# Score weights through four PSUM banks, with the waits for their last copies moved

### Which function is being tuned?

```python
x = features.reshape(b, c, h, s, w, s)                      # s = 4
reduce_feats = x.mean((3, 5)).reshape(b, c, hw).transpose(0, 2, 1)
unf = x.transpose(0, 1, 2, 4, 3, 5).reshape(b, c, hw, n).transpose(0, 2, 3, 1)
q = _ln(reduce_feats, ln_q_w, ln_q_b) @ Wq.T
kv = _ln(unf, ln_kv_w, ln_kv_b) @ Wkv.T
# q, k, v are split into 8 heads of 32 channels
attn = softmax(einsum('bhpd,bhpnd->bhpn', q * scale, k), axis=-1)
aggre = einsum('bhpn,bhpnd->bhpd', attn, v)
return reduce_feats + aggre @ proj_w.T + proj_b
```

### What was edited?

A fourth bank, number 3, joins the turn, and each group waits for the copy of the group four before it; group 3, the first in bank 3, waits for VectorE's copy of the stacked queries that lay there. The banks of the last groups shift with it: groups 4, 5, 6 and 7 now lie in banks 0, 1, 6 and 3. Pixel pairs 0 and 1 wait for groups 4 and 5, `attn_k` (bank 6) for group 6, and the first score product for groups 6 and 7.

```diff
-            G_BANKS = (0, 1, 6)
+            G_BANKS = (0, 1, 6, 3)
...
-                        if i >= 3:
-                            g_taken(t, i - 3)
+                        if i >= 4:
+                            g_taken(t, i - 4)
+                        elif i == 3:
+                            wait(pe, qs_taken_dve, at(t, 2, 2))
...
-                            last = mm(halved(G_BANKS[i % 3])[:, j, :], WKs[:, h, c * P:(c + 1) * P], QS[:, h, :],
+                            last = mm(halved(G_BANKS[i % 4])[:, j, :], WKs[:, h, c * P:(c + 1) * P], QS[:, h, :],
...
-                    elif p == 0:
-                        g_taken(t, HEADS - 2)
-                        g_taken(t, HEADS - 1)
+                    else:
+                        g_taken(t, HEADS - 4 + p)
...
                 def score_pair(t, p):
                     ppq = PAIRS // QUARTERS
                     q = p // ppq
+                    if p == 0:
+                        g_taken(t, HEADS - 2)
+                        g_taken(t, HEADS - 1)
...
-                                if T: g_taken(t, 5)
+                                if T: g_taken(t, 6)
                                 attn_k(a)
```

More of the change, by code:

```diff
@@ L777, in take_g @@
                     copy(G[:, c, :, 2 * pair:2 * pair + 2].rearrange("p l h -> p h l"),
-                         halved(G_BANKS[i % 3])).then_inc(g_taken_act, 1)
+                         halved(G_BANKS[i % 4])).then_inc(g_taken_act, 1)
                 def take_xt(t, p):
@@ L1025, in take_g @@
                     dve.tensor_copy(G[:, c, :, 2 * pair:2 * pair + 2].rearrange("p l h -> p h l"),
-                                    halved(G_BANKS[i % 3])).then_inc(g_taken_dve, 1)
+                                    halved(G_BANKS[i % 4])).then_inc(g_taken_dve, 1)
                 def pixel_stats(t, p):
```

### What does the profiler show before the change?

The page is one execution under the profiler, slowest core; times in us unless marked ns, Lnnn a source line. Parts: engine busy times, 40 slices in busy tenths (PEclk is TensorE's granted clock), DMA queues, the critical chain, the costliest instruction groups (busy, mean ns, idle before and its releaser), DMA issues. The chain is left out here.

```text
span 2912.0 us, 60950 instructions
## 1 busy us (share of the span) xinstructions
PE 2591.8 (89%) x19420; PEld 2312.2 (79%) x19420; DVE 2162.2 (74%) x5313; ACT 1440.2 (49%) x3197; POOL 1300.4 (45%) x1954
## 2 busy tenths in 40 slices
PE   2799999999999999999999999999999985999970
PEld 2688888888888888888888888888888874877760
DVE  3577777777777777777777777777777655777765
ACT  0355555555555555555555555555555532556544
POOL 2534444444444444444444444444444432666665
PEclk8799999999999999999999999999999987999985
DMA  6744444444444444444444444444445304778758
GB/s 217 250 172 155 149 147 150 146 145 145 145 145 145 145 145 145 145 145 145 145 145 145 145 145 145 147 147 148 149 151 180 111 8 161 268 268 268 266 191 346
DMA packets 158413, 484.78 MB, mean 166 GB/s; under 512 B 24224, under 2 KB 63648, under 8 KB 154016
## 3 DMA queue, kind: packets, MB, share of 16 engines
q1 hardware_dynamic: 129744, 438.11, 43.4%
q0 software_dynamic: 13248, 36.72, 3.3%
q10 hardware_dynamic: 15344, 9.00, 1.0%
HBM read 428.69 MB, written 110.76 MB: 185 GB/s over the span
## 5 line engine op out<-in xcount | busy, mean ns | idle before, releaser
L725 ACT ACTIVATE score_weights_or_pooled<-bank 128x512 f32<-128x512 f32 x448 | 352.9, 832 | 440.3 <-PE bank L535 392.2
L505 PE MATMUL bank<-score_weights_or_pooled,x_image 128*128 128x64 f32 x4096 | 513.6, 270 | 0.0
L505 PEld LDWEIGHTS bank<-score_weights_or_pooled,x_image 128*128 128x128 f32 x4096 | 499.1, 193 | 0.0
L535 PEld LDWEIGHTS bank<-attn_spread,x_turned 128*128 128x128 f32 x4096 | 478.5, 194 | 15.2 <-issue 8.6
L535 PE MATMUL bank<-attn_spread,x_turned 128*128 128x64 f32 x4096 | 482.9, 276 | 0.3 <-POOL attn_spread L1339 0.3
L1031 DVE BATCH_NORM_STATS2 bn_pixels<-x_turned 128x6 f32<-128x256 f32 x1024 | 379.9, 416 | 125.4 <-ACT x_turned L725 111.3
L725 ACT ACTIVATE x_turned<-bank 128x512 f32<-128x512 f32 x512 | 305.4, 597 | 300.3 <-PE bank L494 300.1
L928 DVE TENSOR_REDUCE feats<-feats_pixels 128x64 f32<-128x1024 f32 x248 | 300.5, 1212 | 118.0 <-DMA feats_pixels<-in_x 118.0
L494 PE MATMUL bank<-ident,x_image 128*128 128x128 f32 x2048 | 312.7, 276 | 4.4 <-DVE score_weights_or_pooled L1025 1.9
L838 ACT ACTIVATE attn_exp<-bank,minus_max 128x256 f32<-128x256 f32 x512 | 237.7, 471 | 127.0 <-DVE minus_max L1095 126.9
L494 PEld LDWEIGHTS bank<-ident,x_image 128*128 128x128 f32 x2048 | 252.6, 145 | 46.9 <-issue 15.6
(11 more groups left out here) (265 smaller groups left out, 5253.3 us busy)
## 6 DMA issues: line engine op xcount, KB each, us to landing
x_image<-in_x SPq DMA_DIRECT2D x128, 1024.0 KB, 8.1
feats_pixels<-in_x SPq DMA_DIRECT2D x248, 512.0 KB, 4.2
layer_weights<-expert_weights_split SPq DMA_DIRECT2D x111, 512.0 KB, 6.2
rows_by_expert<-spare_rows SPq DMA_DIRECT2D x206, 264.0 KB, 5.0
rows<-rows_by_expert SPq DMA_DIRECT2D x37, 528.0 KB, 6.9
sums<-expert_sums SPq DMA_DIRECT2D x8, 2048.0 KB, 23.3
expert_weights_split<-q_masked SPq DMA_DIRECT2D x18, 512.0 KB, 3.2
out_dram<-sums ACTq DMA_DIRECT2D x8, 1024.0 KB, 5.6
```

The costliest lines, as they stand in the source:

```text
L505: last = mm(banks[2 + q % 2][:, (g % GPQ) * SH:(g % GPQ + 1) * SH], pixels(c, g), G[:, c, g * LPG:(g + 1) * LPG, :], start=(c == 0), stop= ...
L535: last = mm(banks[i % 2][:, (g % GPQ) * SH:(g % GPQ + 1) * SH], XT[:, g, c * P:(c + 1) * P], A[:, g, :, :], start=True, stop=True)
L725: return act.activation(out, in_, ACT.Copy)
```

### How long did it take before?

| | |
|---|---|
| median of three runs | 2921.87 us (2917.99 to 2932.62) |
| profiled execution | 2914.03 us, span 2912.0 us |
| TensorE matmul busy | 2591.8 us, 89% |
| TensorE weight load busy | 2312.2 us, 79% |
| VectorE busy | 2162.2 us, 74% |
| ScalarE busy | 1440.2 us, 49% |
| GpSimd busy | 1300.4 us, 45% |
| granted TensorE clock, mean | 0.965 |

### Faster or slower?

New time over old: 0.9958, so close to no change.

The changed kernel takes 2910.55 us, the median of 15 runs (2901.84 to 2925.72), against 2923.36 us before (15 runs, 2910.07 to 2937.94): a ratio of 0.9958, with a 95% interval of 0.9939 to 0.9977. The profiled execution took 2901.84 us, its span is 2899.7 us, 12.3 us less than before.

A forecast was written before the change was run, and what follows sets the result against it. TensorE was taken to limit the image, but ScalarE the stretch of about 9 us at its head. Releasing the first pixel pair saves 0.4 x 31, about 13 us, of 2921.87, giving 2909 us, range 2901 to 2920.

The forecast's parts named there:

- the fourth bank brings nothing by itself: At each image's head, removing TensorE's 27.2 us of waits between score weight groups brings almost nothing, ScalarE's queue being gapless.
- the 1.3 us ahead of ScalarE's first copy: In the roughly 9 us stretch at each image's head, all ScalarE's idle time, 1.3 us, lies before its first copy.
- Where the waits go: The 0.4 us saved per wait reappears before attention's query product, which already waits 19.9 us and still starts at 948.32.
- Where the gain comes from: Behind the query product, the first pixel pair no longer waits for the last two copies, VectorE's being done at 950.26.
- How large it is: Query product to first pixel pair, 2.06 us against 1.62 us without waits: about 0.4 x 31, about 13 us.
- The time: Whole kernel: 2909 us, with a range of 2901 to 2920, against 2921.87 before.
- The chance of 0.30 for faster by over 0.5%: Whole kernel: 0.30 for faster by over 0.5%, against 0.65 for within 0.5% and 0.05 for slower by over 0.5%.
- The way to slower: Early groups write PSUM during ScalarE's copies: a tenth more on six 1144 ns copies, 0.7 us an image, about 2931 us.

### Why the prediction came out as it did

**That the fourth bank brings nothing by itself: right.** The prediction said that TensorE's 27 us of waits for score weight copies would reappear later, because ScalarE is full in that stretch. With four banks and the pixel pair's old waits the time from image to image was 71.41 us against 71.39 before, and the kernel took 0.9991 of the time before (0.9968 to 1.0013). With three banks in turn and the pixel pair released it was 71.10 us, though all 27.1 us of those waits were still there. What holds TensorE is ScalarE's queue: with one of its six copies given to VectorE on top of the change, the query product started 0.6 us earlier in each image, the time from image to image fell from 71.15 to 70.55 us, and the kernel took 0.9918 of the time before. One reading was off without effect: the 1.3 us ahead of ScalarE's first copy are not all its idle time up to 950.4 us, as its last copy ended at 949.19. The query product waited for the copy ahead of that one, and up to there ScalarE had no gap. The Trainium skill, Perfetto Trace Analysis, section Optimizing Tensor Performance, says that independent matmul groups should rotate through different PSUM banks, so that copying one out overlaps the next group's matmuls. This trace had that overlap with three banks already, and a fourth in the turn gave 71.41 against 71.39 us an image.

**Where the waits go: partly wrong.** The prediction had them all in front of the query product, the one for which TensorE waits next. Its wait grew from 19.9 to 29.0 us, but the larger part, 27.0 us, came up in front of the gate product of attention, which stands between the groups and grew from 0.7 to 27.7 us; 5.5 us stayed with the groups. Before, the group ahead of the gate product was held up by its bank until ScalarE's copy of the turned tokens, which that product needs, had ended as well. With the bank wait gone, the wait for the tokens was still there. It costs nothing in the sum, but it shows a second limit that the prediction did not see.

**Where the gain comes from: right.** The main cause of the measured outcome is that the first pixel pair no longer waits for VectorE's copy of the last group, which stands behind the routing steps of another image. The time from the query product to that pair fell from 2.09 to 1.83 us; every other interval of the image kept its length within 0.04 us. With this wait moved and the groups still in three banks, the time from image to image fell to 71.10 us; with the four banks and this wait as before it stayed at 71.41.

**How large it is: wrong.** The prediction put 0.44 us an image: 2.06 us from the first weight load of the query product to that of the pixel pair, against 1.62 us for an equal product and pair without the wait. It rounded this to 0.4 and took 13 us over 31 images (0.4 x 31 is 12.4, 0.44 x 31 is 13.6). Measured were 0.24 us an image and 7.3 us over the loop. The distance between the two weight loads did fall from 2.06 to 1.62 us, but the matmuls came closer by only 0.26 us. The step that failed is that the starts of weight loads were taken for the time that TensorE gains. Before, the pair's first load started 0.03 us ahead of its matmul; after, it starts 0.21 us ahead, while the product's matmuls still run. So 0.18 of the 0.44 us is a load that starts earlier and moves no matmul. A comparison of matmul starts with the equal product would have been too high as well, though less: that product, in a full stream, takes 1.73 us from start to start, but the query product, after its stall, 1.83 us, as its first matmul took 0.315 us to the second, where the others took 0.215. 2.09 - 1.83 = 0.26 us is what could be had. The Trainium skill, TensorE: Matmul & The Clock Gate, section Architectural detail: the array is 16× 32×32, not 1× 128×128, says that TensorE's queue can pull weight loads ahead of matmuls in flight. The trace agrees: the pair's first load starts 0.21 us ahead of its matmul where TensorE comes from the product without a wait, and 0.03 us ahead where it had to wait for VectorE's copy.

**The time: inside the range, in part by luck.** 2909 us were predicted and 2910.55 measured, 12.8 us less than the 2923.36 of the runs beside them. But the loop accounts for only 7.3 us, and at equal granted clock the two kernels lie 5.2 +- 1.9 us apart. The rest of the difference goes with the clock: the runs of the changed kernel had a mean of 0.9646 and 23 other runs of the kernel before 0.9617, at 2.3 us per 0.001. In the two profiled executions it shows between the last scores and the experts, 97 us at a clock of 0.75 against 90 us at 0.81 for the same work. Why one set of runs was granted more clock is open. The chance of 0.30 for faster by over 0.5%, 14.6 us, was too high for a change that is worth about 7.

**The way to slower: there, but small.** The prediction feared 0.7 us an image from longer copies while TensorE writes other banks. Over the middle of the loop ScalarE's copies grew from 1145 to 1157 ns in the mean, 0.07 us for six, and with four banks in turn the image takes 0.04 us longer up to the gate product than with three (3.22 and 3.18 us). With the moved waits and three banks in turn the copies kept 1145 ns.

**What was left on the table.** The same gain needs no turn through four banks: with only the last group in a fourth bank the image took 71.10 us, 0.05 us less than with the whole change. Before the change the first pixel pair wrote only the bank of group 6, whose copy ended at 949.19, about 1 us before the pair could have started (an estimate: the query product's start at 948.33 plus 1.83 us), and yet it waited for group 7 as well, to 950.26. A kernel with the three old banks and that one wait moved was not run, so whether the fourth bank is needed at all is not shown.

### What carries over to other kernels?

A wait that a trace puts down to a buffer is worth its length only if the engine that frees the buffer has idle time before the next thing that both must meet at. Add up that engine's queue to that point first, and if it is full, take work off it or look for a consumer that waits for a late copy it does not need. When a stall's price is read by comparing two places, compare the starts of matmuls and not of weight loads, which can move ahead without moving a matmul, and compare a product after a stall with one after a stall. And where run times follow the granted clock, settle a change of a quarter of a per cent by the period of the loop.

### What did the runs show of the hardware?

- A product of eight matmuls of 256 columns takes 1.73 us from its start to the next start in a full stream of TensorE, and 1.83 us when it follows a stall: its first matmul takes 0.315 us to the next in place of 0.215.
- The first weight load of four 128-column transposes starts 0.21 us ahead of its matmul when TensorE comes from a product without a wait, and 0.03 us ahead after a wait.
- From the end of VectorE's copy to the start of the matmul that waited for it went 0.15 us (950.26 to 950.41).
- The whole time follows the mean granted clock: 2.3 us per 0.001. Before the change the runs went from 2936.85 us at 0.957 to 2911.09 us at 0.967. In the profiled executions the image loop had 0.99; most of the time at the lower of the two levels, 1.2 GHz, lay before it and after it.
- In the profiled execution of the kernel before, TensorE ran at the lower level from 2345 to 2360 us without a gap in its work; in the four other profiled executions the same work ran at the higher one. The same wait of 1.79 us stood ahead of it in the profiles before and after the change, and what made the difference is open.
